# Attention scores on half of TensorE's rows, in a decoder layer on one core

### What does this kernel compute?

```python
x = x + attn(layernorm(x), W_q, W_k, W_v, W_o)   # x: (4, 512, 128)
x = x + ffn(layernorm(x), w_gate, w_up, w_down)

def attn(X):                                   # H = 16, DH = 8
    Qh, Kh, Vh = split_heads(X @ W_q.T), split_heads(X @ W_k.T), split_heads(X @ W_v.T)
    scores = einsum('bhqd,bhkd->bhqk', rope(Qh), rope(Kh)) * DH ** -0.5
    scores = where(triu(ones((t, t)), 1), finfo.min, scores)
    return join_heads(einsum('bhqk,bhkd->bhqd', softmax(scores), Vh)) @ W_o.T

def ffn(x):                                    # weights int32, scaled by 1/127
    return einsum('bsh,dh->bsd', silu(x @ wg.T) * (x @ wu.T), wd)
```

### What was edited?

Heads are kept in pairs: the even head of a pair on partitions 0 to 50 of `qx` and `kx`, the odd one on 64 to 114. Score products contract over 48 rows (nat) or 51 rows (st) of one half in place of all 128 partitions. The mask product still uses all 128 rows. nat steps that take several heads take heads of one parity, so there are 12 a unit where there were 11. `qx` and `kx` are no longer filled with zeros, at the start or later. Loads, rows of maxima and rows of -1 go in two DMAs, one for each half.

```diff
 
-NAT = [(3, a, 1) for a in range(4)] + [(2, a, 1) for a in range(4)] + [(1, 0, 2), (1, 2, 2), (0, 0, 4)]
+
+HALF = 64
+PAIRS = H // 2
+
+
+NAT = ([(3, a, 1) for a in range(4)] + [(2, a, 1) for a in range(4)]
+       + [(1, 0, 2), (1, 1, 2), (0, 0, 2), (0, 1, 2)])
 
 STS = ([[(a, 0, 0)] for a in range(4)] + [[(a, 1, 0), (a, 3, 384)] for a in range(4)]
-       + [[(2 * p, 2, 0), (2 * p + 1, 2, 256)] for p in range(2)])
+       + [[(e, 2, 0), (e + 2, 2, 256)] for e in range(2)])
 NN, NS = len(NAT), len(STS)
 
 
@@ -108,11 +97,12 @@
         w_int = sb("w_int", [P, 3, HID], I32)
         w_ffn = sb("w_ffn", [P, 3, HID])
         const = sb("const", [P, 2 * T + P])
-        cos, sin, mask = const[:, 0:T], const[:, T:2 * T], const[:, 2 * T:2 * T + P]
+        cos, sin = const[:, 0:T], const[:, T:2 * T]
         ident, ident16 = sb("ident", [P, P]), sb("ident16", [P, P], BF16)
-        mask16 = sb("mask16", [P, P], BF16)
-        minus, zeros = sb("minus", [P, T], BF16), sb("zeros", [P, T], BF16)
-        qx, kx = sb("qx", [P, H, T], BF16), sb("kx", [P, H, T], BF16)
+
+        cut = sb("cut", [P, P], BF16)
+        minus = sb("minus", [P, T], BF16)
+        qx, kx = sb("qx", [P, PAIRS, T], BF16), sb("kx", [P, PAIRS, T], BF16)
         stats, mean_var = sb("stats", [P, B * NB, 6]), sb("mean_var", [P, B * NB, 2])
         rstd = sb("rstd", [P, B * NB])
         stats2, mean_var2, rstd2 = sb("stats2", [P, NB, 6]), sb("mean_var2", [P, NB, 2]), sb("rstd2", [P, NB])
@@ -127,7 +117,7 @@
         pick = sb("pick", [P, 2, 3, 2, P], BF16)
         m_row = sb("m_row", [P, 2, UH * NB])
         m_rest = sb("m_rest", [P, UH * NB])
-        m_parts = sb("m_parts", [P, 3, UH * NB], BF16)
+        m_parts = sb("m_parts", [P, 2, 3, UH // 2 * NB], BF16)
         mT = sb("mT", [3 * UH * NB, P], BF16)
         pT = sb("pT", [P, 2, NS, T])
         o_sb = sb("o_sb", [P, 2, T])
@@ -177,7 +167,7 @@
         split = [sem("split_q"), sem("split_k")]
         va_done, rs1_done, rs2_done = sem("va_done"), sem("rs1_done"), sem("rs2_done")
         MASKS = 5
-        CLEARED = 9
+        CLEARED = 5
         MP, SPLIT = 4, 5
 
         block = ctx.enter_context(nc.Block())
@@ -194,26 +184,29 @@
                 if not (isinstance(u, int) and u * NN + i < ago):
                     pe.wait_ge(max_done, u * NN + i + 1 - ago)
                 o3 = out[:, 0:n * w].rearrange("p (a k) -> p a k", a=n)
+                r0 = HALF * (a0 % 2)
+                rows = slice(r0, r0 + XR)
                 pe.matmul(o3[:, :, P * j:w], ident16[:, :],
-                          mask16[:, :].unsqueeze(1).broadcast_to([P, n, P]) if n > 1 else mask16[:, :].unsqueeze(1),
+                          cut[:, :].unsqueeze(1).broadcast_to([P, n, P]) if n > 1 else cut[:, :].unsqueeze(1),
                           start=True, stop=False, skip_group_check=True)
                 for a in range(n):
-                    h = UH * g + a0 + a
-                    mm = pe.matmul(o3[:, a, :], qx[:, h, P * j:P * j + P], kx[:, h, 0:w],
+                    pair = UH // 2 * g + a0 // 2 + a
+                    mm = pe.matmul(o3[:, a, :], qx[rows, pair, P * j:P * j + P], kx[rows, pair, 0:w],
                                    start=False, stop=True, skip_group_check=True)
                 mm.then_inc(nat_done, 1)
 
             def st_step(u, b, g, i):
 
                 if i == 0:
-                    pe.wait_ge(m_in[g % 2], 16 * (G // 2 * b + g // 2 + 1))
+                    pe.wait_ge(m_in[g % 2], 32 * (G // 2 * b + g // 2 + 1))
                 ago = back(ST_SEQ, g * NS + i)
                 if not (isinstance(u, int) and u * NS + i < ago):
                     pe.wait_ge(exp_done, u * NS + i + 1 - ago)
                 for a, kb, c in STS[i]:
-                    h = UH * g + a
-                    mm = pe.matmul(st_b[ST_SEQ[g * NS + i]][:, c:c + T - P * kb], kx[:, h, P * kb:P * kb + P],
-                                   qx[:, h, P * kb:T], start=True, stop=True)
+                    rows = slice(HALF * (a % 2), HALF * (a % 2) + XR + MR)
+                    pair = UH // 2 * g + a // 2
+                    mm = pe.matmul(st_b[ST_SEQ[g * NS + i]][:, c:c + T - P * kb], kx[rows, pair, P * kb:P * kb + P],
+                                   qx[rows, pair, P * kb:T], start=True, stop=True)
                 mm.then_inc(st_done, 1)
 
             def pv_step(u, g, kb, b, first):
@@ -239,7 +232,7 @@
                 pe.wait_ge(const_done, 1)
                 pe.wait_ge(mp, n)
                 pe.transpose(m_b[0][0:3 * UH * NB, 0:P // 2].bitcast(BF16),
-                             m_parts[:, :, :].rearrange("p c m -> p (c m)"), ident16[:, :]).then_inc(mt_done, 1)
+                             m_parts[:, :, :, :].rearrange("p e c m -> p (e c m)"), ident16[:, :]).then_inc(mt_done, 1)
 
             def four_T(out, src, done):
                 for i in range(NB):
@@ -309,9 +302,9 @@
                             ng = (g + 1) % G
                             nb_ = b + 1 if g == G - 1 else b
                             if p == 0 and first and g == 0:
-                                pe.wait_ge(pair_in[0], 32)
+                                pe.wait_ge(pair_in[0], 64)
                             if p == 0 and ng % 2 == 0:
-                                pe.wait_ge(pair_in[ng // 2], 48 * nb_ + 32)
+                                pe.wait_ge(pair_in[ng // 2], 64 * (nb_ + 1))
                             nat_step(u + 1, ng, p)
                         if first and g == 3 and p == 0:
                             pe.wait_ge(const_done, 3)
@@ -440,12 +433,12 @@
                 if n == 2:
                     mm.then_inc(picked, 1)
             pe.wait_ge(const_done, 2)
-            pe.wait_ge(ones_in, 32)
             for i in range(NN):
-                a = NAT[i][1] + NAT[i][2] - 1
-                pe.wait_ge(act_in, a + 1 if a < 2 else a + 3)
-                pe.wait_ge(dve_in, min(a, 1) + 1)
+                pair = NAT[i][1] // 2 + NAT[i][2] - 1
+                pe.wait_ge(act_in, pair + 1)
+                pe.wait_ge(dve_in, pair + 1)
                 nat_step(0, 0, i)
+            pe.wait_ge(ones_in, 64)
             pe.wait_ge(xtc_done, 2)
             pe.wait_ge(vc_done, 1)
             values(1)
@@ -508,7 +501,8 @@
                 dve.wait_ge(nat_done, u * NN + i + 1)
                 if i == 0 and not (isinstance(u, int) and u < 2):
                     dve.wait_ge(mp, MP * (u - 1))
-                dve.reduce_max(m_row[:, g % 2, NB * a0 + j:NB * (a0 + n - 1) + j + 1:NB],
+                c = 2 * NB * (a0 % 2) + NB * (a0 // 2) + j
+                dve.reduce_max(m_row[:, g % 2, c:c + NB * (n - 1) + 1:NB],
                                nat_b[NAT_SEQ[g * NN + i]][:, 0:n * w].rearrange("p (a k) -> p a k", a=n),
                                AX.X).then_inc(max_done, 1)
 
@@ -667,7 +661,7 @@
             dve.wait_ge(id_in, 16)
             dve.wait_ge(c_in, 16)
             dve.tensor_copy(ident16[:, :], ident[:, :]).then_inc(const_done, 1)
-            dve.tensor_copy(mask16[:, :], mask).then_inc(const_done, 1)
+            dve.tensor_copy(cut[:, :], const[:, 2 * T:2 * T + P]).then_inc(const_done, 1)
             dve.wait_ge(x_in, 16)
             spread1(NB, NB, 1)
             means1(NB, NB, 1)
@@ -682,9 +676,8 @@
             left(1)
 
             dve.wait_ge(picked, 2)
-            dve.wait_ge(clear_done, 6)
-            for s in range(2):
-                dve.tensor_copy(kx[0:XR, s, :], pick_b[1][0][64 * s:64 * s + XR, :]).then_inc(dve_in, 1)
+            for pair in range(2):
+                dve.tensor_copy(kx[0:HALF + XR, pair, :], pick_b[1][pair][0:HALF + XR, :]).then_inc(dve_in, 1)
             for i in range(NN):
                 row_max(0, 0, i)
             body(0, True, False)
@@ -757,7 +750,7 @@
 
             def max_rows(u, b, g):
                 if not (isinstance(u, int) and u == 0):
-                    act.wait_ge(m_in[(g - 1) % 2], 16 * (G // 2 * b + (g + 1) // 2))
+                    act.wait_ge(m_in[(g - 1) % 2], 32 * (G // 2 * b + (g + 1) // 2))
                 copy_out(mT[:, :], m_b[0][0:3 * UH * NB, 0:P // 2].bitcast(BF16), mt_done, u + 1, mtc_done)
 
             def xn_T(b):
@@ -834,7 +827,7 @@
 
 
             act.wait_ge(id_in, 16)
-            act.wait_ge(clear_done, 4)
+            act.wait_ge(clear_done, 3)
             terms = [(m, part) for n, part in RUNS for m in range(n)]
             heads_i = ident[:, 0:UH * DH].rearrange("p (a s i) -> p a s i", a=2, s=2)
             for t, both in enumerate(terms):
@@ -843,22 +836,18 @@
                     last = act.activation(to[:, :, :, DH * t:DH * t + DH], heads_i, ACT.Copy)
             last.then_inc(pick_set, 1)
 
-            def row_copy(w, a):
-
-                act.activation((qx, kx)[w][0:XR, a, :], pick_b[w][a // 2][64 * (a % 2):64 * (a % 2) + XR, :],
+            def row_copy(pair):
+
+                act.activation(qx[0:HALF + XR, pair, :], pick_b[0][pair][0:HALF + XR, :],
```

(65 more changed lines are left out.)

### What did one profiled run look like?

One profiled execution on the slowest core, in us unless ns is written; L12 is line 12 of the kernel. 1 busy time (PEld: TensorE's weight loads), 2 busy tenths in 40 slices (PEclk: granted clock), 3 DMA queues, 4 the chain that ended last, 5 costly groups with the idle time before them and its releaser, 6 DMA issues.

```text
span 260.5 us, 4932 instructions
## 1 busy us (share of the span) xinstructions
PE 226.4 (87%) x1582; PEld 111.4 (43%) x1582; DVE 178.7 (69%) x364; ACT 126.0 (48%) x260; POOL 99.3 (38%) x194
## 2 busy tenths in 40 slices
PE   7284779999679999799799999798999999998785
PEld 2132244343315454344255363434463543555365
DVE  2948689987526687968547688768577786832564
ACT  4012715574805565475517382738075645647231
POOL 7717012965400429461402275643113524044110
PEclk9759999999959999999979999999999999999999
DMA  6602583032800070307401343037013400001001
GB/s 205 215 0 45 129 151 42 9 117 87 162 3 2 2 127 2 122 3 192 57 4 40 75 53 123 0 125 123 2 40 73 56 6 1 1 4 40 3 0 40
DMA packets 16650, 16.16 MB, mean 62 GB/s; under 512 B 1752, under 2 KB 15288, under 8 KB 16632
## 3 DMA queue, kind: packets, MB, share of 16 engines
q1 hardware_dynamic: 16632, 15.93, 26.2%
HBM read 8.59 MB, written 6.95 MB: 60 GB/s over the span
## 4 chain that ended last, share of the span: by engine, by line
PE 52%; DMA 15%; DVE 11%; ACT 7%; issue 6%; POOL 6%; SPq 2%; DVEq 0%; ACTq 0%; POOLq 0%
PE o L229 13%; DMA kx<-k_scr 10%; PE nat L202 8%; PE st L215 6%; PE nat L197 6%; PE misc L257 5%; ACT pT L752 4%; DVE xn L533 4%; PE misc L298 3%; PE misc L246 3%; DMA k_scr<-parts 3%; PE misc L290 3%; DVE m_row L511 3%; POOL pT L916 2%; POOL parts L932 1%
## 5 line engine op out<-in xcount | busy, mean ns | idle before, releaser
L511 DVE TENSOR_REDUCE m_row<-nat 128x1 f32<-128x512 f32 (+3 forms) x176 | 109.5, 640 | 41.8 <-PE nat L202 39.8
L752 ACT ACTIVATE pT<-st 128x512 f32<-128x512 f32 x160 | 86.2, 604 | 44.9 <-PE st L215 44.5
L916 POOL TENSOR_SCALAR_AFFINE_SELECT pT<-pT 128x512 f32<-128x512 f32 (+1 forms) x80 | 41.3, 543 | 73.5 <-ACT pT L752 73.4
L202 PE MATMUL nat<-kx,qx 128*128 128x512 bf16 (+3 forms) x256 | 64.5, 304 | 0.0
L215 PE MATMUL st<-qx,kx 128*128 128x512 bf16 (+3 forms) x256 | 56.5, 300 | 2.0 <-ACT pT L752 1.0
L197 PE MATMUL nat<-mask,ident 128*128 128x128 bf16 (+2 forms) x176 | 43.8, 249 | 11.7 <-DMA kx<-k_scr 6.7
L229 PE MATMUL o<-pT,v_aug 128*32 128x256 f32 (+3 forms) x512 | 49.6, 464 | 0.7 <-POOL pT L916 0.7
L197 PEld LDWEIGHTS nat<-mask,ident 128*128 128x128 bf16 x176 | 17.0, 97 | 62.9 <-DVE m_row L511 27.3
L215 PEld LDWEIGHTS st<-qx,kx 128*128 128x128 bf16 x256 | 22.6, 98 | 19.1 <-issue 8.8
L202 PEld LDWEIGHTS nat<-kx,qx 128*128 128x128 bf16 x256 | 23.8, 98 | 8.7 <-issue 1.0
L257 PE MATMUL misc<-xnT,w_proj 128*128 128x512 f32 (+1 forms) x32 | 19.2, 706 | 0.8 <-ACT xnT L756 0.8
(11 more groups left out here) (107 smaller groups left out, 220.5 us busy)
## 6 DMA issues: line engine op xcount, KB each, us to landing
qx<-q_scr SPq DMA_DIRECT2D x7, 384.0 KB
kx<-k_scr SPq DMA_DIRECT2D x7, 384.0 KB
q_scr<-parts SPq DMA_DIRECT2D x3, 384.0 KB, 2.4
k_scr<-parts SPq DMA_DIRECT2D x3, 384.0 KB, 2.6
x_sb<-in_x SPq DMA_DIRECT2D x1, 768.0 KB, 7.2
q_scr<-parts SPq DMA_DIRECT2D x3, 256.0 KB, 2.7
k_scr<-parts SPq DMA_DIRECT2D x3, 256.0 KB, 2.9
out<-x SPq DMA_DIRECT2D x3, 256.0 KB, 2.4
```

Of the source, the lines that this page charges most:

```text
L202: mm = pe.matmul(o3[:, a, :], qx[:, h, P * j:P * j + P], kx[:, h, 0:w], start=False, stop=True, skip_group_check=True)
L511: dve.reduce_max(m_row[:, g % 2, NB * a0 + j:NB * (a0 + n - 1) + j + 1:NB], nat_b[NAT_SEQ[g * NN + i]][:, 0:n * w].rearrange("p (a k) -> p ...
L752: act.activation(pT[:, g % 2, i, 0:w], st_b[ST_SEQ[g * NS + i]][:, 0:w], ACT.Exp, scale=SCALE).then_inc(exp_done, 1)
L916: pool.affine_select(out=v, in_=v, compare_op=ALU.is_ge, fill=0.0, base=0, pattern=[[0, hi - lo], [1, P]], channel_multiplier=-1).then_inc ...
```

### What were the times without the change?

| | |
|---|---|
| time, median of 3 | 263.8 us (263.38 to 264.48) |
| span of the profiled execution | 260.5 us |
| PE busy | 226.4 us (87%), 1582 matmuls |
| DVE busy | 178.7 us (69%) |
| ACT busy | 126.0 us (48%) |
| POOL busy | 99.3 us (38%) |
| PE's share of the chain that ended last | 52% |
| DMA's share of that chain | 15% |
| nat scores (L202) | 64.5 us, x256 |
| mask products (L197) | 43.8 us, x176 |
| st scores (L215) | 56.5 us, x256 |
| normalized x (L533) | 11.4 us, x16 |
| row maxima (L511) | 109.5 us, x176 |

### Faster or slower?

Slower: a run takes 24.2% more time than it did.

The changed kernel took 330.01 us (median of 4, 324.7 to 334.17) against 263.59 us (263.36 to 264.48) before, in the same session. It is 66 us slower, a ratio of 1.242, 95% interval 1.230 to 1.254.

What follows compares the result with a forecast made beforehand. The prediction took the start, then TensorE (12.83 of 13.00 us in a steady unit), to set the time. 263.8 - 6 (start) + 22 (shape changes) = 280 us, 8 in 10 between 257 and 292.

Steps and rivals of the forecast that it cites:

- The start's gain of 6 us: At the kernel's start: without zero fills the first projection begins some 5 us earlier, fewer head copies give perhaps 1 us.
- Loads split in two and no zero fills: Loads and maximum rows: splitting them in two while dropping the zero fills about cancels, so no term in the sum.
- The price of a change of shape, and their number: TensorE, steady units: about 0.09 us per change, some 28 more per unit, 2.5 us; 38 us over 15 units.
- About a third may hide: TensorE, steady units: about a third of the 38 us may hide behind 0.2 to 1.6 us idle; net 22 us.
- a change of rows may be cheaper: TensorE's array: changing rows may cost less than changing columns, priced at about 0.09 us; part of taking 22 us net.
- Nothing back from running the halves side by side: Score products: no gain from overlap, since one step's products share parity and the next starts with a whole-array mask.
- The other side, 258 us if changes of rows were free: TensorE: whole-to-half row changes cost nothing, only the start's gain stays, 258 us; any faster outcome was given 0.31.

### Why the prediction failed

**The main cause.** Half-array score products stand between whole-array masks. That costs TensorE a pause of about 0.1 us at each change of array shape, and it also left TensorE at the lower of its two clock levels (1.2 in place of 2.4 GHz) for long stretches. Against the same kernel with whole-array scores (253.7 us), the changed kernel is 76 us slower. Its trace splits that in two. Four units that run at full clock in both take 15.06 us in place of 12.41 us on average, 2.65 us more; for the 15 stretches from unit to unit that is 40 us, the direct price of the changes. The 15 stretches together take 262.2 us against 184.5 us, 77.7 us more, and the 38 us that are left come with the low clock: a unit at clock 0.50 takes 23.03 us where it took 12.02 us at 1.00. With the 9 us that the rest of the change gains this gives 263.6 - 9 + 40 + 38 = 333 us. The changed kernel also fills nothing with zeros at the start and reaches its first transpose of maxima 3 us before the one with whole-array scores (34.34 against 37.20 us); that leaves 330 us, and 330 us were measured.

**The start's gain of 6 us: about right, but not the only gain.** Without the fills the four instructions for the normalized x of the first sequence took 1.11 us in place of 5.83 us, the first scores began 7.4 us earlier, and the first transpose of maxima 4.5 us earlier (34.34 against 38.84 us). With whole-array scores and each array filled once at the start the kernel took 253.7 us against 262.7 us. That kernel reaches its first transpose only 1.6 us before the old one (37.20 us), so some 7 us of its gain come from later on.

**Loads split in two and no zero fills were said to cancel: they did not.** TensorE's waits for the loads of k went from 6.7 to 1.2 us with whole-array scores. Which of the two does it was not separated, nor how much of the later gain comes with a clock of 1.00 in three stretches where the old kernel had 0.86 to 0.91.

**The price of a change of shape, and their number: right.** The prediction took 0.09 us from the step into products on 32 columns, in the old trace, and counted 28 more changes, 2.5 us a unit. Mask to scores takes 0.16 in place of 0.06 us and st scores to mask 0.31 in place of 0.22 us; a unit has 37 changes in place of 9, and it is 2.65 us longer.

**"About a third may hide", and a change of rows may be cheaper: wrong.** The 38 us so counted were cut to 22 us, and 40 us were measured: compared with whole-array scores nothing was hidden, and a change of rows costs what one of columns does. In the old layout, with the mask alone on 64 rows, a unit has 28 changes and is 1.5 us longer (14.13 against 12.62 us), and the kernel lost 18 us (280.8 against 262.7 us).

**The clock: the step that is missing.** The prediction's sum has no term for the granted clock; it priced the changes in a steady unit at clock 1.00 and left every other product at its old time. The mean fell from 0.961 to 0.802, worth 38 us, about as much as the changes of shape. Either error alone takes the time out of the range of 257 to 292 us: 280 + 38 = 318 us, and 280 + 18 = 298 us.

What brought the clock down is shown by contrast. With whole-array scores and more changes of rows than the changed kernel has (323.05 us) it was 0.947 to 0.952, and with whole-array scores and fewer changes (280.8 us) 0.944 to 0.957. With whole-array scores and no change of rows after the first unit (253.7 us) it was 0.958 to 0.973. With half-array scores and no change of rows inside a step (269.7 us) it was 0.881 to 0.916. With both it was 0.790 to 0.820. With only the nat scores on half of the rows (281.2 us) it was 0.933 to 0.969, low in one stretch early on and full afterwards. With half-array scores and each whole-array mask doubled it was 0.835 to 0.942, in spite of more work. So much of the clock was lost only where all score products used half of the array, less where only the nat scores did, and most where changes of rows stood between them. The numbers come from three sessions, in which the kernel before stayed within 0.941 to 0.967, and the run without changes of rows also overlaps its products, so how much half-array products alone cost is not shown. That TensorE has no waits does not keep the clock up: the units at half clock show it busy 100% of the time (a busy count that includes the modelled ends of products). How the chip weighs rows, columns and pauses was not measured, and what makes the clock rise again in the middle of the changed kernel stays open.

**Nothing back from running the halves side by side: right here.** In the changed kernel no such overlap shows in the steps read, since a whole-array mask stands between products of different halves. With the mask on the half of its scores there was: two products started at the same 152.53 us and a step took 0.22 us. But the waits for row maxima grew to 6.2 us, the clock was 0.881 to 0.916, and the time was 269.7 us, still above the old kernel.

**The other side, 258 us if changes of rows were free:** they are not. The kernel closest to that case, with whole-array scores, took 253.7 us.

### What carries over to other kernels?

Before putting products on half of the array, look for whole-array products between them: one in each step cost 0.2 us a step here, and in the order of this kernel the halves gave nothing back. Count the changes of array shape in TensorE's order before narrowing a product, with a price read from a change that the trace already has. And treat the granted clock as a result of the work, not as a given: products that use fewer rows at the same length lowered it here, and then every product is slower, the untouched ones too (the first feed-forward products took 800 ns on average in place of 602). The 9 us that the rest of the change gains were measured on a kernel that adds two heads in each score; whether a correct kernel can have them without half-array scores was not tried.

### What did the runs show of the hardware that was not expected?

- With score products on half of the rows TensorE stayed at the 1.2 GHz level for whole units in which it is busy 100% of the time (23.03 us at clock 0.50), while a kernel with more changes of rows and whole-array scores ran at 0.947 to 0.952.
- With half-array scores the same kernel differs widely from one execution to the next: 304 to 335 us for the doubled mask, with a clock of 0.942 to 0.835, where seven executions of the kernel before, on the same chip, stay within 260.25 to 262.7 us.
- Products on different halves of the rows really start together (152.53 us both); the step fell to 0.22 us from the 0.64 us of the changed kernel, and still the kernel was slower than before (269.7 against 262.7 us).
- A change between whole-array and half-array rows cost TensorE 0.09 to 0.10 us, the same as a change from 128 to 32 columns.
